# Integer-softmax attention on one core: row maximum and remainder by exact bfloat16 matmuls, division by an integer sum of float bits, a new order of work on every engine

### What does this kernel compute?

```python
def log_int_softmax(x, scale, bits=S_BITS):
    x_int = x / scale
    x_int = x_int - jnp.max(x_int, axis=-1, keepdims=True)
    n = 30.0
    x0_int = jnp.floor(-0.6931 / scale)
    x_int = jnp.maximum(x_int, n * x0_int)
    q = jnp.floor(x_int / x0_int)
    r = x_int - x0_int * q
    ...
    z = r * (r + b_int) + c_int
    exp_int = jnp.maximum(jnp.floor(z * jnp.exp2(n - q)), 0.0)
    exp_sum = jnp.sum(exp_int, axis=-1, keepdims=True)
    ratio = jnp.round(exp_sum / jnp.maximum(exp_int, 1.0))
    big = jnp.floor(jnp.log2(ratio))
    big = big + jnp.where(ratio - jnp.exp2(big) >= jnp.exp2(big - 1.0), 1.0, 0.0)
    qmax = 2.0 ** bits
    out = jnp.exp2(-jnp.clip(big, 0.0, qmax - 1.0))
    return jnp.where((big >= qmax) | (exp_int == 0.0), 0.0, out)
...
attn = jnp.einsum('bhnd,bhmd->bhnm', q, k) * Dh ** (-0.5)
attn = fq_act(attn, s_attn)
attn = log_int_softmax(attn, s_attn)
o = jnp.einsum('bhnm,bhmd->bhnd', attn, v)
```

### What was edited?

The passes over a unit are divided anew among the engines. A chunk has a pitch of 88 columns in place of 87, so a full pass has 1,496 elements. The scores go to int32 and from there to bfloat16, and the row maximum is taken from those by two halvings (44 and 22 columns wide) and a reduction. TensorE takes off the maximum: it adds the scores times the identity and the maxima times minus the identity into PSUM, and later the remainder, as the clipped differences times the identity plus the quotients times x0 on a diagonal. Ln, Exp, the Newton step and the rounding of the ratio are gone. In their place VectorE multiplies by the reciprocal of the row sum, ScalarE makes a line from the share, and VectorE adds the bits of the share and of the line as integers. Its upper 16 bits become the class of the weight, which ScalarE turns into the bits of a bfloat16 power of two while it copies out what TensorE turned. The turned chunks now lie in the banks of the scores, and scores are made three units ahead.

The removed lines, which the listing above holds, and lists of semaphore names are left out of this diff.

```diff
--- before.py
+++ after.py
@@ -3159,43 +3159,73 @@
             pool.wait_ge(reduced, 1)
+PITCH = 88
+FLAT = CHUNKS * PITCH
+CLASS0 = 0x42FF
+LEAST = 16
+SUBTRACT = ((0, 5, 0, PITCH), (5, 6, 0, 72), (5, 6, 72, PITCH), (6, 11, 0, PITCH), (11, 12, 0, 56), (11, 12, 56, PITCH),
+            (12, CHUNKS, 0, PITCH))
+def apart(sb):
+    wide = sb[:, 0:3 * PER_BANK * PITCH].rearrange("r (c n k) -> r c n k", c=3, k=PITCH)[:, :, :, 0:NT]
+    rest = sb[:, 3 * PER_BANK * PITCH:FLAT].rearrange("r (n k) -> r n k", k=PITCH)[:, :, 0:NT]
+    return wide, rest
+def chunks_of(sb):
+    return sb[:].rearrange("r (n k) -> r n k", k=PITCH)
 def log_int_stage(kit, QK, VB, out, con, heads):
     nc = kit.nc
...
+    s_qk, ninv_x0, bound, whole_x0, half_b, rest_c, sigma = (con[:, j:j + 1] for j in (0, 3, 11, 12, 13, 14, 4))
     to_int = con[0:NT, 15:16]
     U = UNITS
...
+    AHEAD = 3
+    SLOPE = float(np.float32(2.0 ** 23 / 3.0))
+    NEAR = float(np.float32(1.5) - np.float32(4 * 2.0 ** -23))
     with kit.stage("log_int") as ctx:
         blocks, filled = heads.of, heads.filled
...
+        raw, power, line, sure = (kit.sb(ctx, n, [128, FLAT], I32) for n in ("raw", "power", "line", "sure"))
+        square, e, share = (kit.sb(ctx, n, [128, FLAT]) for n in ("square", "e", "share"))
+        score, above, lift, classes = (kit.sb(ctx, n, [128, FLAT], BF16) for n in ("score", "above", "lift", "classes"))
+        wT = kit.sb(ctx, "wT", [NT, 4, PAD], BF16)
+        half, quarter = kit.sb(ctx, "half", [128, CHUNKS, PITCH // 2], BF16), kit.sb(ctx, "quarter", [128, CHUNKS, PITCH // 4], BF16)
+        top = kit.sb(ctx, "top", [128, CHUNKS], BF16)
+        total, recip = kit.sb(ctx, "total", [128, CHUNKS]), kit.sb(ctx, "recip", [128, CHUNKS])
+        bias = kit.sb(ctx, "bias", [128, 2])
+        minus, times_x0 = kit.sb(ctx, "minus", [128, 128], BF16), kit.sb(ctx, "times_x0", [128, 128], BF16)
         ps = kit.ps(ctx, "ps", [128, 4, 512])
...
+        mid = kit.ps(ctx, "mid", [128, 3, 512])
         p_out = kit.ps(ctx, "p_out", [NT, 2, 256])
...
+        turned = ps[0:NT, 0:3, :].bitcast(BF16)
+        flat = mid[:].rearrange("r c w -> r (c w)")[:, 0:FLAT]
...
         block = ctx.enter_context(nc.Block(no_gpsimd_drain=True))
         K_v = QK[:, 1].rearrange("p k (b t) -> p k b t", t=NT)
+        has = lambda j: 0 <= j < U
         @block.gpsimd
         def _(pool):
...
+            for k, value in enumerate((2.0 ** 21, 128.0 * (LEAST + CLASS0))):
                 nc.gpsimd.memset(bias[:, k:k + 1], value).then_inc(made, 1)
+            nc.gpsimd.memset(raw[:], -1024).then_inc(made, 1)
         @block.sync
         def _(sp):
@@ -3206,30 +3236,61 @@
         @block.tensor
         def _(pe):
...
+            def scores(j):
                 pe.wait_ge(filled[j % 2], 16 * HH * HALVES * (j // 2 + 1))
                 if j >= 1:
                     pe.wait_ge(raw_ready, j)
...
+                if has(j - 4):
+                    pe.wait_ge(wT_ready, j - 3)
                 packed_scores(nc, ps, [blocks[j % 2][:, s, :] for s in range(4)], K_v, j).then_inc(scores_done, 1)
...
+            def take_off_top(j):
+                pe.wait_ge(top_ready, j + 1)
+                if j >= 1:
+                    pe.wait_ge(squared, j)
+                for c in range(3):
+                    at = slice(512 * c, min(512 * c + 512, FLAT))
+                    nc.tensor.matmul(flat[:, at], kit.identb[:], score[:, at], start=True, stop=False, skip_group_check=True)
+                for a, z, k, upto in SUBTRACT:
+                    ins = nc.tensor.matmul(flat[:, a * PITCH + k:(z - 1) * PITCH + upto], minus[:],
+                                           across(top[:, a:z], 2, upto - k), start=False, stop=True, skip_group_check=True)
+                ins.then_inc(less_done, 1)
+            def remainder(j):
+                pe.wait_ge(lift_ready, j + 1)
+                for k, (by, of) in enumerate(((kit.identb, above), (times_x0, lift))):
+                    for c in range(3):
+                        at = slice(512 * c, min(512 * c + 512, FLAT))
+                        ins = nc.tensor.matmul(flat[:, at], by[:], of[:, at], start=(k == 0), stop=(k == 1),
+                                               skip_group_check=True)
+                ins.then_inc(rem_done, 1)
+            def turn(j):
+                pe.wait_ge(class_ready, j + 1)
+                pe.wait_ge(raw_ready, min(j + AHEAD, U - 1) + 1)
+                for n in range(CHUNKS):
+                    ins = nc.tensor.transpose(turned[:, n // 8, (n % 8) * 128:(n % 8 + 1) * 128],
+                                              classes[:, n * PITCH:n * PITCH + NT], kit.identb[:])
+                ins.then_inc(turned_done, 1)
+            def weigh(j):
+                pe.wait_ge(wT_ready, j + 1)
+                if j >= 1:
+                    pe.wait_ge(stored, j)
+                weigh_values(nc, p_out, wT, VB, j).then_inc(weighed, 1)
+            pe.wait_ge(cleared, 3)
+            for j in range(-AHEAD, U + 1):
+                if has(j + 1):
+                    take_off_top(j + 1)
+                if has(j - 1):
+                    turn(j - 1)
+                if has(j + 1):
+                    remainder(j + 1)
+                if has(j - 1):
+                    weigh(j - 1)
+                if has(j + AHEAD):
+                    scores(j + AHEAD)
         @block.scalar
         def _(act):
@@ -3237,143 +3298,128 @@
             a = nc.scalar.activation
             def take(j):
...
+                act.wait_ge(scores_done, j + 1)
                 if j >= 1:
...
+                    act.wait_ge(cut, j)
+                wide, rest = in_banks(ps)
+                to_wide, to_rest = apart(raw)
+                a(to_wide, wide.rearrange("r c (n k) -> r c n k", k=NT), ACT.Copy, scale=s_qk)
+                a(to_rest, by_chunk(rest), ACT.Copy, scale=s_qk).then_inc(raw_ready, 1)
+            def lift_up(j):
+                act.wait_ge(less_done, j + 1)
+                a(above[:], flat, ACT.Relu, bias=bound).then_inc(above_ready, 1)
+            def copy_turned(j):
+                act.wait_ge(turned_done, j + 1)
+                if j >= 1:
+                    act.wait_ge(weighed, j)
+                whole, to = turned.bitcast(I16), wT[:].bitcast(I16)
+                for s in range(2):
+                    a(to[:, 2 * s:2 * s + 2, 0:512], whole[:, s].rearrange("p (s w) -> p s w", s=2), ACT.Relu,
+                      bias=bias[0:NT, 1:2], scale=-128.0)
+                a(to[:, :, 512:PAD], whole[:, 2, 0:128].rearrange("p (s w) -> p s w", s=4), ACT.Relu,
+                  bias=bias[0:NT, 1:2], scale=-128.0).then_inc(wT_ready, 1)
+            def lines(j):
+                act.wait_ge(share_ready, j + 1)
+                a(line[:], share[:], ACT.Relu, bias=bias[:, 0:1], scale=-SLOPE).then_inc(line_ready, 1)
+            def powers(j):
+                act.wait_ge(lift_ready, j + 1)
+                a(power[:], lift[:], ACT.Copy, scale=2.0 ** 23).then_inc(power_ready, 1)
+            def squares(j):
+                act.wait_ge(rem_done, j + 1)
+                a(square[:], flat, ACT.Square, bias=half_b).then_inc(squared, 1)
             act.wait_ge(made, 3)
...
+            for j in range(-AHEAD, U + 1):
+                if has(j + 1):
+                    lift_up(j + 1)
+                if has(j - 1):
+                    copy_turned(j - 1)
+                if has(j):
+                    lines(j)
+                if has(j + 1):
+                    powers(j + 1)
+                    squares(j + 1)
+                if has(j + AHEAD):
+                    take(j + AHEAD)
         @block.vector
         def _(dve):
             v = nc.vector
...
             def exponential(j):
...
+                dve.wait_ge(squared, j + 1)
                 dve.wait_ge(power_ready, j + 1)
...
+                v.scalar_tensor_tensor(e[:], square[:], rest_c, power[:].bitcast(F32), ALU.add, ALU.mult).then_inc(e_ready, 1)
             def sum_up(j):
                 dve.wait_ge(e_ready, j + 1)
...
+                v.tensor_reduce(total[:], chunks_of(e)[:, :, 0:NT], AX.X, ALU.add).then_inc(summed, 1)
+            def quotient(j):
+                dve.wait_ge(above_ready, j + 1)
+                v.tensor_scalar(lift[:], above[:], ninv_x0, whole_x0, ALU.mult, ALU.add).then_inc(lift_ready, 1)
+            def divide(j):
                 dve.wait_ge(summed, j + 1)
...
+                v.tensor_scalar(total[:], total[:], 1.0, None, ALU.max).then_inc(floored, 1)
+                dve.wait_ge(floored, j + 1)
+                v.reciprocal(recip[:], total[:]).then_inc(recip_ready, 1)
+                dve.wait_ge(recip_ready, j + 1)
+                v.scalar_tensor_tensor(chunks_of(share), chunks_of(e), NEAR, across(recip[:], 2, PITCH), ALU.mult,
+                                       ALU.mult).then_inc(share_ready, 1)
+            def clip(j):
+                dve.wait_ge(raw_ready, j + 1)
+                if j >= 1:
```

(95 more changed lines are left out.)

36 lines of the change are left out of this document (removed).

### What does the profiler show before the change?

One profiled execution on the slowest core, in us unless ns is written; L12 is line 12 of the kernel. 1 busy time (PEld: TensorE's weight loads), 2 busy tenths in 40 slices (PEclk: granted clock), 3 DMA queues, 4 the chain that ended last, 5 costly groups with the idle time before them and its releaser, 6 DMA issues. The chain is left out here.

```text
span 2408.4 us, 35424 instructions
## 1 busy us (share of the span) xinstructions
PE 1609.9 (67%) x11782; PEld 1331.6 (55%) x11782; DVE 1402.3 (58%) x2759; ACT 1136.3 (47%) x2195; POOL 342.1 (14%) x417
## 2 busy tenths in 40 slices
PE   3688879849805476665697833333596399459996
PEld 2366658637603243355697622333486399459995
DVE  6588962351178899978333779997615411453223
ACT  4466752303335688863121469997422155312221
POOL 0000000017700000001341000000000242034431
PEclk9799979969955699986799865555698599779998
DMA  4200010306520000004474000000003354437775
GB/s 84 70 18 18 21 26 4 94 20 176 164 78 1 7 5 6 2 1 123 150 221 158 23 5 4 5 4 0 13 1 93 113 181 148 138 121 223 225 218 193
DMA packets 137245, 189.80 MB, mean 79 GB/s; under 512 B 51661, under 2 KB 111213, under 8 KB 137069
## 3 DMA queue, kind: packets, MB, share of 16 engines
q1 hardware_dynamic: 116289, 146.91, 20.0%
q0 software_dynamic: 15360, 36.72, 5.3%
q10 hardware_dynamic: 5420, 3.91, 0.6%
HBM read 150.21 MB, written 33.68 MB: 76 GB/s over the span
## 5 line engine op out<-in xcount | busy, mean ns | idle before, releaser
L989 DVE TENSOR_TENSOR 36_l3f_mlp_hidden<-36_l3f_mlp_gate,36_l3f_mlp_first 128x512 f32<-128x512 f32 x51 | 35.1, 688 | 172.6 <-ACT 36_l3f_mlp_gate L967 105.3
L2747 PE MATMUL 25_log_int_turned<-identb,25_log_int_ratio 128*87 128x128 bf16 x272 | 32.7, 316 | 121.4 <-DVE 25_log_int_ratio L3341 121.4
L1245 PE MATMUL 2_performer_p_u<-perf_proj,2_performer_yT 128*87 128x512 f32 (+1 forms) x204 | 94.3, 607 | 10.6 <-DVE 2_performer_arg L1406 9.4
L882 PE MATMUL 36_l3f_mlp_first<-36_l3f_mlp_xT,36_l3f_mlp_w 128*128 128x128 f32 x816 | 101.1, 278 | 0.0
L2747 PEld LDWEIGHTS 25_log_int_turned<-identb,25_log_int_ratio 128*87 128x87 bf16 x272 | 29.2, 194 | 123.0 <-DVE 25_log_int_ratio L3341 123.0
L882 PEld LDWEIGHTS 36_l3f_mlp_first<-36_l3f_mlp_xT,36_l3f_mlp_w 128*128 128x128 f32 x816 | 96.9, 195 | 0.0
L1005 DVE TENSOR_SCALAR 9_l0f_mlp_y<-9_l0f_mlp_second,l0f_routing_weight 128x192 f32<-128x192 f32 x51 | 21.3, 418 | 112.0 <-DMA l0f_results<-9_l0f_mlp_y,l0f_routing_put 79.3
L1003 DVE TENSOR_TENSOR 32_l3a_mlp_y<-32_l3a_mlp_second,l3a_experts_b_rows 128x192 f32<-128x192 f32 x29 | 10.4, 358 | 130.2 <-issue 95.7
L967 ACT ACTIVATE 36_l3f_mlp_gate<-36_l3f_mlp_first 128x512 f32<-128x512 f32 x51 | 30.5, 597 | 115.1 <-PE 36_l3f_mlp_first L887 115.1
L896 PE MATMUL 36_l3f_mlp_second<-l3f_experts_w,36_l3f_mlp_hidden 128*128 x408 | 80.0, 340 | 0.0
L989 DVE TENSOR_TENSOR 22_l1f_mlp_hidden<-22_l1f_mlp_gate,22_l1f_mlp_first 128x512 f32<-128x512 f32 x29 | 20.0, 688 | 99.9 <-ACT 22_l1f_mlp_gate L967 99.9
(11 more groups left out here) (904 smaller groups left out, 5097.4 us busy)
## 6 DMA issues: line engine op xcount, KB each, us to landing
36_l3f_mlp_w<-in_L_ffn_w_dram SPq DMA_DIRECT2D x51, 768.0 KB
22_l1f_mlp_w<-in_L_ffn_w_dram SPq DMA_DIRECT2D x29, 768.0 KB, 4.7
32_l3a_mlp_w<-in_L_attn_W_dram SPq DMA_DIRECT2D x29, 576.0 KB, 4.0
9_l0f_mlp_w<-in_L_ffn_down_w_dram SPq DMA_DIRECT2D x51, 192.0 KB
l3a_experts_w<-in_L_attn_W_dram SPq DMA_DIRECT2D x8, 576.0 KB, 8.3
l1a_blocks<-l1a_qkb SPq DMA_DIRECT2D x192, 5.4 KB, 1.8
l1f_experts_w<-in_L_ffn_w_dram SPq DMA_DIRECT2D x8, 384.0 KB, 6.7
l2a_blocks<-l2a_qkb SPq DMA_DIRECT2D x192, 5.4 KB, 1.8
```

The costliest lines, as they stand in the source:

```text
L882: nc.tensor.matmul(to(t + a * PAIRS), of[:, t + a * PAIRS, :], at[:, 0, :], start=(t == 0), stop=True, skip_group_check=True)
L989: v.tensor_tensor(hidden[j % 2][:], gate[j % 2][:], first[j % 2][1][:, 0, 0:HT, :], ALU.mult).then_inc(hidden_done, 1)
L1245: ins = t.matmul(p_u[:, k, 0:(EIGHT - h) * M], yT[b % 2][:, k, :], proj[:, h:EIGHT, :].rearrange("p h m -> p (h m)"), start=True, stop=True)
L2747: ins = nc.tensor.transpose(turned[:, n // 8, (n % 8) * 128:(n % 8 + 1) * 128], w[:, n * NT:(n + 1) * NT], kit.identb[:])
```

### How fast was the old version?

| what | value |
|---|---|
| median of 3 timed runs | 2467.28 us |
| lowest and highest timed run | 2457.35 and 2469.4 us |
| span of the profiled execution | 2408.4 us |
| mean granted TensorE clock over the span | 0.814 |
| busy over the whole span: TensorE | 1609.9 us (67%) |
| busy over the whole span: VectorE | 1402.3 us (58%) |
| busy over the whole span: ScalarE | 1136.3 us (47%) |

### What was predicted before the run?

VectorE was taken to bound the softmax stage: its unit falls from 16.25 to about 12.3 us, saving 15 x 3.95 = 59 us, plus 3 us in the tail; 62 us off 2467 gives about 2405 us, range 2385 to 2432 us.

### Did it help?

New time over old: 0.9687, so faster.

| what | before | after |
|---|---|---|
| median of 4 timed runs each | 2467.64 us | 2386.28 us |
| lowest and highest | 2457.35 and 2469.4 us | 2381.72 and 2391.17 us |
| span of the profiled execution shown | 2408.4 us | 2379.3 us |
| span, kernel before profiled once more | 2458.7 us | |
| stage of the softmax, first to last instruction | 283.2 us | 209.7 us |

The ratio of the times is 0.9687, with a 95% interval of 0.966 to 0.9714. The kernel became faster by 81 us. The profiled execution of before, whose rows stand ahead of the prediction, was a quick one in a stage that nobody touched: its experts of level 0 took 131.7 us, against 159 to 162 us in every other profile of this study. So whole spans are not compared with it. Its softmax stage took 283.2 us, and that of the second profile of before 283.1 us, so its rows hold.

What follows compares the result with a forecast made beforehand.

Steps and rivals of the forecast that it cites:

- relieved ScalarE: Softmax stage, each unit: ScalarE falls to four passes of 1.53 us, copy out 2.3 and take 1.7, some 10.1 us.
- VectorE bounds the stage, before and after: Softmax stage: VectorE, busy for 241.72 of 248 us before, sets the unit's time, falling from 16.25 to about 12.3 us.
- The terms of the sum: VectorE's work in one softmax unit after the change: four passes near 1.7 us plus shorter work, about 12.2 us.
- The ring of square, subtraction, lift, quotient, share, line, power and next square: Chain across engines from one softmax unit's square to the next: about 11.8 us, just under VectorE's work.
- Fill and tail: Ends of the softmax stage: fill stays about as long, tail 3 us shorter since Ln and Exp leave it.
- TensorE's price: TensorE in each softmax unit: four added passes of 1,496 columns cost 4.6 us, in all about 10.2 us.
- The way to a slower kernel: Softmax units: VectorE idles behind TensorE's 2.3 us products and ScalarE's copy; 16.9 us a unit, about 2477 us; slower 0.03.

### Why was the prediction right, and why it was 19 us short of the gain?

The main cause of the outcome is VectorE's work in one unit of the softmax stage. The stage handles 16 units in a row. In its steady stretch VectorE was busy for 97% before, and a unit took 16.25 us. After, VectorE is busy for 96%, and a unit takes 11.65 us. The 15 periods make 69.0 of the 73.5 us that the stage lost. With the subtraction of the maximum and the remainder put back on VectorE, and all else as changed, the unit took 15.02 us and the stage 260.8 us, 51.1 us more. So more than two thirds of the stage's gain is the two full passes that went to TensorE. The other 22.4 us belong to the rest of the change, the cheaper maximum, clip and division and the shorter tail, and no run divides them. The change also relieved ScalarE, which the prediction had at 10.1 us a unit (its passes add up to 10.3). That was needed too: ScalarE was busy for 93% of the stretch before, about 15.1 us a unit (an estimate, 230.55 / 248 of 16.25 us), so by this estimate less work on VectorE alone would not have brought the unit below that.

- **VectorE bounds the stage, before and after: right.** For the kernel before, this rests on the busy share alone. For the changed one, leaving out the seven matmuls that add the maxima (1.2 us of TensorE's work in each unit) left the steady period at 11.65 us, while 3.5 us more of passes on VectorE made the mean period 15.02 us.
- **The terms of the sum: four full passes, clip, quotient, halvings, classes, column work, store, in all 12.2 us, taken as 12.3: this step was too high.** The four full passes measured 6.89 us, the clip 0.93, halvings and reduction 1.45, column work 0.44 and the store 0.61, each within 0.1 us of what was put down. The quotient from bfloat16 to bfloat16 took 0.66 us and not 0.8, and the classes 0.94 us and not 1.2. VectorE's instructions also overlap by a net 0.27 us a unit, which the sum left out. The terms as written add up to 12.1, not 12.2, so in all 0.2 us came from rounding up and that addition. Against these 0.4, 0.27 and 0.2 us stand 0.2 us by which the other terms came out above their prices. What is left is 0.65 us a unit, or 10 us in 15 units, and it is why 59 us were forecast for the periods where they gave 69.
- **The ring of square, subtraction, lift, quotient, share, line, power and next square, put at 11.8 us: right in kind, a little long.** It is 11.5 us with TensorE at half clock. With the integer sum of share and line left out, VectorE had about 9.95 us of work and the unit still took 11.24 us, and 11.50 us in every unit whose subtraction ran wholly at half clock. With the matmuls of the maxima left out as well it took 10.56 us. So VectorE's work and the ring lie 0.2 us apart in the changed kernel.
- **Fill and tail: right in sign.** The fill stayed at 17.7 us, as forecast. The tail lost 4.5 us where 3 were put down.
- **TensorE's price, 2.3 us at half clock for each of its two products and 10.2 us a unit in all: too low for the subtraction, with no effect on the period of the changed kernel.** In one unit the subtraction took 2.7 us from its first weight load at 1512.43 to the end of the maxima at 1515.13 us, with a granted clock of 0.50. The price came from matmuls of 348 columns at 0.27 us, 0.77 ns a column, and at half clock a matmul of 512 columns took 0.43 us, 0.83 ns a column; so the 2,992 columns make 2.5 us, and the load in front and the end of the last matmul come on top. The remainder took 1.4 us in the same unit, because the granted clock had risen to 1.00 by then. TensorE has time for both: its recorded busy time is about 7.3 us a unit (109.48 of 175 us), and what ends last is VectorE.
- **The way to a slower kernel (VectorE idle behind TensorE's products, 16.9 us a unit, 2477 us) did not come about, but one like it is near.** With scores made two units ahead and not three, the same work took 17.20 us a unit and the kernel 2473.72 us in one run, since VectorE's clip waited 5.9 us for ScalarE in each unit. The kernel before took 2454.99 us on that chip.

The forecast of 2405 us was 19 us above the measured 2386.28 us, which is inside its range of 2385 to 2432 us but close to its lower end. Of the 19 us, 10 are the periods and 1.5 the tail. The stage accounts for 73.5 of the 81 us of the medians, and 73.5 us off 2467.64 us make a ratio of 0.970, inside the measured interval of 0.966 to 0.9714. The other 7.9 us have no cause that the runs show. Without them the time would have been 2394 us; that it fell within 1.3 us of the range's end is in that part chance. The kernel's time and the stage's also parted the other way: with the matmuls of the maxima left out the stage was 76.0 us shorter than before, and the kernel 67.9 us shorter than one run of the kernel before on its chip. The start of the softmax stage, ahead of which the change has only a few column operations, moved between 1423.3 and 1436.9 us from profile to profile, leaving out the first profile of before, which was quick in a stage that nobody touched, and 7.8 us of the difference between the two spans (2458.7 and 2379.3 us) lie ahead of the stage.

The Trainium skill bears on the quotient and the halvings. Its page "VectorE: DVE Perf Modes", in the section "The perf-mode tier table (the rule you actually need)", says that tensor_scalar reaches four times the plain rate on bfloat16 in SBUF and twice on float32, tensor_tensor twice on bfloat16 only, and tensor_reduce never more than the plain rate. The trace agrees in the order of the prices: a full scalar pass took 0.66 us between bfloat16 tiles and 0.93 us from int32, and a tensor_tensor of 748 bfloat16 elements took 0.55 us, as long as a reduction of 374.

### What carries over to other kernels?

When one engine is busy for 97% of a stage, price the change by that engine's instructions alone, each by a row of the same form and type, and count from start to start, since durations overlap. Then lay out the ring of one unit across the engines at the slower TensorE clock. If it comes within a few tenths of a microsecond of the engine's sum, as here (11.5 against 11.65 us), the next saving on that engine is worth little (1.7 us of work a unit gave 0.4), and the ring has to be shortened with it (both together gave 1.1). A pass that an exact matmul with an identity can do is well placed on TensorE when the full engine has work of other units to cover the matmul. How many units ahead the scores are made can decide whether it has: here three ahead gave 11.65 us a unit and two ahead 17.20.

### What did the runs show of the hardware?

- More work on TensorE did not make its clock steady. In the changed stage the granted clock was 0.75 on average (0.52 before), and it switched inside the units: in the unit of 1512 us the subtraction ran at 1.2 GHz, after TensorE had been idle for some 2.8 us, and the remainder at 2.4 GHz (0.81 us for its first three matmuls). In 12 of the 16 units the whole subtraction ran at 1.2 GHz, with 2.73 us from its first weight load to the start of the lift. On the Trainium skill's page "TensorE: Matmul & The Clock Gate", section "Wait — 56ns, not 53.3ns?", a matmul of 512 columns starts 426.7 ns after the one in front of it at the low clock and 215.7 ns at the high one, and the trace agrees with the first: the second score matmul, of 512 columns, starts at 1512.84 us together with the load for the third, and the load behind that, which goes with the start of the third, stands at 1513.27, 0.43 us later.
- With less work TensorE was granted a lower clock. With seven matmuls fewer in each unit the granted clock in the stage fell from 0.75 to 0.59, and TensorE's busy time rose from 109.48 us in 175 us to 120.54 us in 174 us. With the integer sum left out, taking the same seven away lowered the clock from 0.80 to 0.66. With all 16 matmuls of the subtraction and the remainder gone, and their work on VectorE, it was 0.50. Each is one profile.
- VectorE's integer sum appears as a custom instruction on 2,992 elements of uint16. It took 1.71 us, no more than a float32 pass of 1,496.
- A reduction takes as long on VectorE as a float32 pass with two full inputs (1,479 elements in 1.70 us), and bfloat16 does not help it: 374 elements took 0.55 us, so 1,105 fewer saved 1.15 us, 1.04 ns each. By the same rate a bfloat16 reduction of the full 1,496 would take about 1.7 us (an estimate), and the two halvings with the short reduction took 1.45 us.
